# Two of eight weight tiles have their first four codebook steps summed on TensorE; two turns of x and the places of w_q move

## The chip, the cores and the metric

One NeuronCore of one Trainium2 chip runs the whole kernel. The metric is the device time of one execution in microseconds: 735.84 us, the median of three runs (735.67 to 736.85). PE is TensorE, DVE VectorE, ACT ScalarE, POOL GpSimd, SP the engine whose queue issues most DMAs.

## The reference

```python
x: (128, 64, 1024) f32;  codebook: (128,);  weight: (1024, 1024);  scale_log: (1024, 8, 1)
lora_delta = lora_B @ lora_A * (32.0 / 64)
cb = codebook / max(max(abs(codebook)), 1e-8)
scale = exp(scale_log)
normalized = (weight + lora_delta).reshape(1024, 8, 128) / scale
thresholds = (cb[:-1] + cb[1:]) * 0.5
quantized = cb[searchsorted(thresholds, normalized, side="left")]
w = (quantized - normalized) + normalized
w_eff = (w * scale).reshape(1024, 1024) + lora_delta
out = x + x @ w_eff.T
```

The codebook is random and not sorted, so the search visits only some thresholds. The kernel reduces it to a short list of pieces: a base value, and thresholds in rising order with the value that holds above each. All inputs are f32.

## The kernel before, in words

The weight is made in eight tiles t of 128 rows by 1024 columns; x @ w_eff.T is then computed over 8192 rows of x. Five engines run instruction lists that are written out by hand, in order, and wait for each other's semaphores; nothing is moved by a scheduler.

**Making one tile.** PE multiplies the two LoRA factors (`make_delta`, L881) into PSUM. DVE adds this to the raw weight (`add_delta`, L494) and scales it (`normalize`, L500). ACT keeps a copy of delta (`copy_delta`, L717) and fills w_q with the base value (`start_q`, L733). Then come the pieces: for k = 1 to 8 ACT makes a mask "normalized above threshold k" (`masks`, L745, four mask buffers) and DVE overwrites w_q with value k where it is set (`pick`, L535; the value lies in PSUM). Pieces from the ninth on go through a loop whose length is read from the data (`masks_rest`, L755; `pick_rest`, L546; here the value lies in SBUF); it runs once with these inputs. POOL finishes the tile in five steps (`finish`, L381 to L393: subtract, add, scale, add delta, add 1 on the diagonal, which brings in "x +") into w_eff. DVE does this for the last tile (L575 to L586). PE turns w_eff (`turn_w`, L898), ACT rounds the turned tile to its high half (`hi_of_w`, L721), DVE subtracts to get the low half (`lo_of_w`, L524).

**x.** A group is 256 rows of x. DVE turns it (`prepare_x`, L440), ACT makes its high half (`hi_of_x`, L711), POOL its low half (`split_resident`, L371). Four groups stay in SBUF while the weight is made.

**The sums.** Output block b (256 columns) needs weight tiles 2b and 2b + 1. It consists of eight units of 24 matmuls (`sum_up`, L913: high by high, high by low, low by high); ACT copies each unit out (`put_unit`, L727), SP stores it. Between the units PE turns later weight tiles; `turns_at` gives the unit behind which each turn stands, `puts_at` on ACT the tile and piece behind which each unit copy stands. Then come two more groups against all columns, and a loop over pairs of groups (L952 to L954) that uses seven products instead of eight, until the end.

**What sets the order around the change.** DVE's list is a loop over tiles: pieces 1 to 3, in every second tile the low half of an earlier one, piece 4, addition and scaling of the next tile, pieces 5 to 8, the loop of the rest. Four turns of x stand in tiles 0 and 2. w_q has two places that alternate, so tile t + 2 waits until POOL is done with tile t. Raw weights have three places; a load (`load_w`) waits until POOL has done the second step of the tile that lay there. The stores of units stand in the same SP queue as these loads.

Of the kernel before, what the change touches and what calls it, by code (L numbers as in the profile page):

```python
# [16 lines left out]
P = 128  # L17
ALU = mybir.AluOpType
# [16 lines left out]
def cond_residual_kernel(nc, x, codebook, weight, scale_log, lora_a, lora_b, out):  # L35
    I = x.shape[-1]
# [21 lines left out]
    FIXED = 8  # L58
    SG = NG - RES - STD
# [9 lines left out]
    with ExitStack() as ctx:  # L69
# [70 lines left out]
        value = sb("value", [P, 2])  # L140
        trips = sb("trips", [P, 1], I32)
# [35 lines left out]
        picked = sem("picked")  # L177
        q_less = sem("q_less")
# [54 lines left out]

        def turned_x(g):
            return x_t1[:] if g == 1 else x_t[:]
# [5 lines left out]
        def whole(t):  # L241
            parts = [w.rearrange("p (a c i) -> p a c i", a=Q, c=C) for w in (w_q[:, t % 2], delta[t % 3][:])]
            return w_eff[:].rearrange("p c a i -> p a c i"), *parts

        def scaled(t):
            sc = scale[:, t * GROUPS:(t + 1) * GROUPS].unsqueeze(2).broadcast_to([P, GROUPS, GSIZE])
            return w_q[:, t % 2].rearrange("p (g n) -> p g n", g=GROUPS), sc
# [10 lines left out]
        def _(sp):  # L258
# [39 lines left out]
            store_units(0, 4)  # L298
            load_w(6)
            store_units(4, 8)  # L300
            load_w(7)
            store_units(8, 16)
# [34 lines left out]
        def _(pool):  # L337
# [30 lines left out]
            pool.tensor_scalar(s_p2[:], s_k[:], 127.0, 8388608.0, ALU.add, ALU.mult).then_inc(powers_made, 1)  # L368
            def split_resident(g):
# [4 lines left out]
            def finish(t):  # L374
# [3 lines left out]
                q, n = w_q[:, t % 2], w_raw[:, t % 3]  # L378
# [43 lines left out]
        def _(dve):  # L422
# [103 lines left out]

            def pick(t, first, last):
                q = w_q[:, t % 2]
                for k in range(first, last + 1):
                    if k == 1:  # L530
                        dve.wait_ge(wq_set, t + 1)
                    else:
                        dve.wait_ge(piece_done, FIXED * t + k - 1)
                    dve.wait_ge(mask_made, FIXED * t + k)
# [3 lines left out]
            def pick_rest(t):  # L538
                q = w_q[:, t % 2]
                dve.wait_ge(piece_done, FIXED * (t + 1))  # L540
# [8 lines left out]
            for t in range(OT):  # L549
                pick(t, 1, 2 if t == 0 else 3)  # L550
                if t in (2, 4, 6):
                    lo_of_w(t - 2)
                if t == 0:
                    prepare_x(0)
                pick(t, 3 if t == 0 else 4, 4)
                if t < OT - 1:
                    add_delta(t + 1)
                    normalize(t + 1)
# [475 lines left out]
```

## Time and profile before

| what | value |
|---|---|
| median of three runs | 735.84 us (735.67 to 736.85) |
| profiled execution, its own time | 736.59 us |
| its span, first to last instruction | 734.8 us |
| PE busy | 670.9 us (91%) |
| DVE busy | 461.3 us (63%) |
| ACT busy | 264.7 us (36%) |
| POOL busy | 224.9 us (31%) |
| share of PE in the chain that ended last | 80% (DVE 10%, ACT 3%, POOL 2%) |
| mean granted clock of PE | 0.998 |

The span and the busy times belong to the one profiled execution; about 1.8 us of its time lie around the span. The shares are means over two unlike parts: the first 169 us, in which the weight is made, and the rest, in which PE multiplies almost without a gap. In the first part each engine's list has to be read tile by tile.

### The profile page before, as it was taken

Reading aid. Unit: us, or ns where it says so; the run is one execution under the profiler, and the core shown is the slowest. Engines: PE = TensorE matmul, PEld = TensorE weight load, DVE = VectorE, ACT = ScalarE, POOL = GpSimd, SP = SyncE. Lnnn points to the kernel's source line nnn. Section 1 sums busy time; section 2 is a strip of 40 time slices with the busy share of each in tenths; the row PEclk is TensorE's granted clock in tenths of the full one; section 3 lists DMA queues with packets and bytes.
Section 4 is the critical chain, followed back from the end, with each engine's and each line's share of the span. In section 5 each row is a group of like instructions: output and inputs, shape, how many; then the busy total and the mean of one; then the engine's idle time right before and its main releaser. Section 6 shows DMA issues by size and latency. Waiting matters only on the chain.

```text
span 734.8 us, 9624 instructions
## 1 busy us (share of the span) xinstructions
PE 670.9 (91%) x3250; PEld 558.6 (76%) x3250; DVE 461.3 (63%) x497; ACT 264.7 (36%) x336; POOL 224.9 (31%) x165
## 2 busy tenths in 40 slices
PE   3233989898999999999999999999999999999997
PEld 1011978898988888888888888888888888888886
DVE  6899999997943555555555555555555555555542
ACT  2777878843332222222222222222222222222210
POOL 2286756530011222222222222222222222222210
PEclk9999999999999999999999999999999999999999
DMA  9331121261611334433434434444444343333311
GB/s 199 92 78 36 44 66 58 53 150 42 139 58 50 103 106 114 110 100 105 114 114 114 114 114 114 114 114 114 114 114 114 114 114 112 104 106 100 93 58 57
DMA packets 50068, 72.19 MB, mean 98 GB/s; under 512 B 4672, under 2 KB 41664, under 8 KB 50048
## 3 DMA queue, kind: packets, MB, share of 16 engines
q1 hardware_dynamic: 48864, 71.84, 35.4%
q10 hardware_dynamic: 1184, 0.10, 0.1%
q8 instruction: 11, 0.18, 0.1%
q14 instruction: 9, 0.07, 0.0%
HBM read 38.37 MB, written 33.55 MB: 98 GB/s over the span
## 4 chain that ended last, share of the span: by engine, by line
PE 80%; DVE 10%; ACT 3%; issue 3%; POOL 2%; DMA 1%; DVEq 0%; ACTq 0%; POOLq 0%
PE acc L913 12%; PE p_delta L953 10%; PE p_delta L952 10%; PE p_delta L954 10%; PE p_turn L953 6%; PE acc L953 6%; PE acc L952 6%; PE p_turn L952 6%; PE acc L954 6%; PE p_turn L954 6%; DVE w_q L535 6%; ACT mask L745 2%; DVE w_q L546 1%; DMA s_log<-in_L_cond_scale_log_dram 1%; DVE w_raw L494 1%
## 5 line engine op out<-in xcount | busy, mean ns | idle before, releaser
L409 POOL TENSOR_TENSOR op_f_s<-op_f_a,op_f_b 128x512 f32<-128x512 f32 x26 | 33.6, 1292 | 407.5 <-DVE op_f_b L634 407.5
L815 ACT CAST op_hi_a<-op_f_a 128x1024 fp32r<-128x1024 f32 x26 | 27.4, 1053 | 272.9 <-DVE op_f_a L634 272.9
L913 PE MATMUL acc<-w_hi,x_hi 128*128 128x256 f32 (+1 forms) x320 | 94.7, 312 | 11.2 <-DVE w_lo L524 10.1
L913 PE MATMUL acc<-w_hi,x_lo 128*128 128x256 f32 (+1 forms) x320 | 93.4, 308 | 0.0
L913 PE MATMUL acc<-w_lo,x_hi 128*128 128x256 f32 (+1 forms) x320 | 93.3, 308 | 0.0
L535 DVE COPY_PREDICATED w_q<-mask,acc 128x1024 f32<-128x1024 uint16 x64 | 84.8, 1325 | 4.9 <-ACT mask L745 2.6
L952 PE MATMUL p_delta<-w_hi,op_hi_a 128*128 128x512 f32 x208 | 80.9, 389 | 0.0
L953 PE MATMUL p_delta<-w_lo,op_hi_a 128*128 128x512 f32 x208 | 80.9, 389 | 0.0
L954 PE MATMUL p_delta<-w_hi,op_lo_a 128*128 128x512 f32 x208 | 80.9, 389 | 0.0
L913 PEld LDWEIGHTS acc<-w_hi,x_hi 128*128 128x128 f32 x320 | 62.4, 195 | 18.1 <-DVE w_lo L524 11.2
L639 DVE TENSOR_TENSOR op_lo_a<-op_f_a,op_hi_a 128x1024 fp32r<-128x1024 f32 x26 | 31.9, 1226 | 66.1 <-POOL op_f_s L415 66.1
L745 ACT ACTIVATE mask<-w_raw,pieces 128x1024 bf16<-128x1024 f32 x64 | 71.3, 1152 | 4.0 <-DVE w_q L535 2.1
L815 ACT CAST op_hi_s<-op_f_s 128x512 fp32r<-128x512 f32 x78 | 48.4, 621 | 52.9 <-POOL op_f_s L409 25.0
L913 PEld LDWEIGHTS acc<-w_lo,x_hi 128*128 128x128 f32 x320 | 62.5, 195 | 2.5
L913 PEld LDWEIGHTS acc<-w_hi,x_lo 128*128 128x128 f32 x320 | 62.3, 195 | 2.5
L643 DVE TENSOR_TENSOR y_out<-y_out,acc 128x512 f32<-128x512 f32 x52 | 35.8, 688 | 44.6 <-PE acc L954 44.6
L643 DVE TENSOR_TENSOR u<-u,p_delta 128x512 f32<-128x512 f32 x26 | 17.9, 688 | 67.2 <-PE p_delta L954 67.2
L639 DVE TENSOR_TENSOR op_lo_s<-op_f_s,op_hi_s 128x512 fp32r<-128x512 f32 x78 | 53.3, 685 | 0.0
L643 DVE TENSOR_TENSOR y_out<-u,p_turn 128x512 f32<-128x512 f32 x52 | 35.6, 684 | 19.3 <-PE p_turn L954 19.3
L881 PE MATMUL p_delta<-a_sb,b_t 64*128 64x512 f32 x32 | 23.0, 856 | 25.3 <-ACT delta L717 23.2
L952 PEld LDWEIGHTS p_delta<-w_hi,op_hi_a 128*128 128x128 f32 x208 | 39.0, 188 | 8.1
L954 PEld LDWEIGHTS p_delta<-w_hi,op_lo_a 128*128 128x128 f32 x208 | 39.0, 188 | 8.1
(129 smaller groups left out, 1513.8 us busy)
## 6 DMA issues: line engine op xcount, KB each, us to landing
x_raw<-in_x_dram SPq DMA_DIRECT2D x120, 256.0 KB, 5.4
out_dram<-y_out SPq DMA_DIRECT2D x56, 512.0 KB, 2.7
w_raw<-in_L_cond_weight_dram SPq DMA_DIRECT2D x8, 512.0 KB, 3.6
out_dram<-y_out SPq DMA_DIRECT2D x32, 128.0 KB, 1.9
x_even<-in_x_dram SPq DMA_DIRECT2D x8, 256.0 KB, 6.7
y_out<-in_L_cond_lora_B_dram SPq DMA_DIRECT2D x1, 256.0 KB, 4.5
a_sb<-in_L_cond_lora_A_dram SPq DMA_DIRECT2D x1, 256.0 KB, 6.5
y_out<-in_condB_codebook_dram ACTq DMA_DIRECT2D x1, 64.0 KB, 4.8
```

The lines of the kernel that those rows point to most:

```text
L409: pool.tensor_tensor(s3, a11, s1, ALU.subtract).then_inc(s_made, 1)
L494: dve.tensor_tensor(n, n, p_delta[:], ALU.add).then_inc(delta_added, 1)
L535: dve.copy_predicated(q, mask[:, (t + k - 1) % 4].bitcast(U16), lists[:, NCB + k:NCB + k + 1].broadcast_to([P, I])).then_inc(piece_done, 1)
L639: dve.tensor_tensor(op_lo[k, i][:], op_f[k, i][:], op_hi[k, i][:].bitcast(F32), ALU.subtract).then_inc(op_lo_ready, 1)
L643: dve.tensor_tensor(out, a, b, op).then_inc(merged, 1)
L745: act.activation(mask[:, (t + k - 1) % 4], n, ACT.Relu, bias=pieces[:, 0, k:k + 1]).then_inc(mask_made, 1)
L815: act.copy(op_hi[k, i][:], op_f[k, i][:]).then_inc(op_hi_ready, 1)
L881: ins = pe.matmul(p_delta[:, k:k + H], b_t[:, t * P:(t + 1) * P], a_sb[:, k:k + H], start=True, stop=True)
L913: ins = pe.matmul(dst, xs, ws, start=first, stop=last)
L952: pe.matmul(bank, xh[:, c], hi[:, c], start=opens and c == 0, stop=False, skip_group_check=not opens)
L953: pe.matmul(bank, xh[:, c], lo[:, c], start=False, stop=False, skip_group_check=not opens)
L954: ins = pe.matmul(bank, xl[:, c], hi[:, c], start=False, stop=c == KH - 1, skip_group_check=not opens)
```

## The change

In tiles 0 and 1 the first four pieces are no longer copied one by one. POOL takes the four rises from one value to the next and splits each into three bf16 parts; ACT makes twelve 128x128 bf16 matrices with these parts on the diagonal (step_w). DVE compares the normalized tile with the four thresholds (`steps_of`, 0 or 1 in bf16), PE multiplies the comparisons by the diagonals and sums them up in PSUM, 24 matmuls of 512 columns a tile (`sum_steps`), and ACT's `start_q` writes w_q as that sum plus the base value. Pieces 5 to 8 and the rest follow as before. Tiles 2 to 7 keep the old way.

Beside that: x groups 2 and 3 are turned in tiles 2 and 3 instead of 0 and 2; w_q has four places for tiles 0 to 3; the low halves, unit copies, stores and the last three turns of w move by some places. Cut to the core:

```diff
+    SUMMED = 4
+    SUMMED_TILES = 2
...
+        step_mask = [at(f"step_mask{i}", [P, SUMMED, I], kb, BF16) for i, kb in enumerate((8, 40))]
+        step_w = at("step_w", [P, 3, SUMMED, P], 24, BF16)
-        w_q = at("w_q", [P, 2, I], 140)
+        w_q = [at(f"w_q{i}", [P, I], kb) for i, kb in enumerate((140, 144, 56, 60))]
...
@@ POOL
+            pool.wait_ge(pieces_ready, 1)
+            then(pool.tensor_tensor(rise[:], pieces[:, 1, 1:SUMMED + 1], pieces[:, 1, 0:SUMMED], ALU.subtract))
+            for part in range(2):
+                then(pool.tensor_copy(rise_bf[:, part], rise[:]))
+                then(pool.tensor_tensor(rise[:], rise[:], rise_bf[:, part], ALU.subtract))
+            then(pool.tensor_copy(rise_bf[:, 2], rise[:]))
+            pool.tensor_copy(rise_parts[:], rise_bf[:]).then_inc(rise_ready, 1)
...
-                if t in (0, 2):
-                    split_resident(2 + t // 2)
+                if t in (1, 2):
+                    split_resident(1 + t)
@@ DVE
+                dve.wait_ge(normalized, t + 1)
+                for k in range(SUMMED):
+                    dve.tensor_scalar(step_mask[t % 2][:, k], w_raw[:, t % 3], pieces[:, 0, k + 1:k + 2], 0.0,
+                                      ALU.add, ALU.is_gt).then_inc(step_made, 1)
...
+            steps_of(0)
+            next_tile(0)
+            steps_of(1)
+            prepare_x(0)
+            prepare_x(1)
+            pick(0, 5, FIXED)
+            rest_of(0)
+            next_tile(1)
+            pick(1, 5, FIXED)
+            rest_of(1)
+            for t in range(SUMMED_TILES, OT):
+                pick(t, 1, 2)
+                if t < RES:
+                    prepare_x(t)
+                pick(t, 3, 4)
+                if t < OT - 1:
+                    next_tile(t)
+                if t in (4, 6):
+                    lo_of_w(t - 2)
+                pick(t, 5, 5)
+                if t == 2:
+                    lo_of_w(0)
+                pick(t, 6, 7)
+                if t == 2:
+                    lo_of_w(1)
+                pick(t, FIXED, FIXED)
+                if t in (4, 6):
+                    lo_of_w(t - 1)
+                rest_of(t)
@@ ACT
-                if t >= 2:
-                    act.wait_ge(q_whole, t - 1)
-                act.copy(w_q[:, t % 2], pieces[:, 1, 0:1].broadcast_to([P, I])).then_inc(wq_set, 1)
+                if t >= 4:
+                    act.wait_ge(q_whole, t - 3 if t < 6 else t - 1)
+                if t < SUMMED_TILES:
+                    act.wait_ge(summed, t + 1)
+                    act.activation(q_of(t)[:], acc[:, 0:2].rearrange("p a n -> p (a n)"), ACT.Identity,
+                                   bias=pieces[:, 1, 0:1]).then_inc(wq_set, 1)
...
+            copy_delta(0)
+            act.wait_ge(rise_ready, 1)
+            for k in range(SUMMED):
+                for part in range(3):
+                    ins = act.activation(step_w[:, part, k], ident[:], ACT.Copy, scale=rise_parts[:, part, k:k + 1])
+                ins.then_inc(step_w_ready, 1)
+            masks(0, 5, FIXED)
+            copy_delta(1)
             start_q(0)
+            hi_of_x(0, 1)
+            hi_of_x(1, 2)
+            masks_rest(0)
+            masks(1, 5, 5)
+            start_q(1)
+            masks(1, 6, 7)
+            copy_delta(2)
+            masks(1, FIXED, FIXED)
+            masks_rest(1)
@@ PE
+            def sum_steps(t):
+
+                if t:
+                    pe.wait_ge(wq_set, t)
+                for k in range(SUMMED):
+                    if t == 0:
+                        pe.wait_ge(step_w_ready, k + 1)
+                    pe.wait_ge(step_made, SUMMED * t + k + 1)
+                    for part in range(3):
+                        for h in range(2):
+                            ins = pe.matmul(acc[:, h], step_w[:, part, k], step_mask[t % 2][:, k, h * H:(h + 1) * H],
+                                            start=k == 0 and part == 0, stop=k == SUMMED - 1 and part == 2)
+                ins.then_inc(summed, 1)
...
             make_delta(1)
+            sum_steps(0)
             make_delta(2)
+            sum_steps(1)
+            make_delta(3)
             turn_w(0)
-            make_delta(3)
             turn_w(1)
-            turns_at = {3: 2, 7: 3, 11: 4, 15: 5, 20: 6, 23: 7}
+            pe.wait_ge(wq_set, SUMMED_TILES)
+            turns_at = {3: 2, 7: 3, 11: 4, 14: 5, 19: 6, 21: 7}
```

On DVE, at the start of the weight tiles (L494 and L500 are the addition and scaling of the next tile, L440 a turn of x, L546 the rest), the list before reads

```order
L535 COPY_PREDICATED w_q<-mask,acc 128x1024 x2
L440 STREAM_TRANSPOSE x_t<-x_even 128x8x8x32
L535 COPY_PREDICATED w_q<-mask,acc 128x1024 x2
L494 TENSOR_TENSOR w_raw<-w_raw,p_delta 128x1024
L500 TENSOR_TENSOR w_raw<-w_raw,acc 128x1024
L440 STREAM_TRANSPOSE x_t_71<-x_raw 128x8x8x32
L535 COPY_PREDICATED w_q<-mask,acc 128x1024 x4
L440 STREAM_TRANSPOSE x_t<-x_even 128x8x8x32
```

and after the change

```order
L564 TENSOR_SCALAR step_mask_59<-w_raw,pieces 128x1024 x4
L525 TENSOR_TENSOR w_raw<-w_raw,p_delta 128x1024
L531 TENSOR_TENSOR w_raw<-w_raw,acc 128x1024
L564 TENSOR_SCALAR step_mask_60<-w_raw,pieces 128x1024 x4
L471 STREAM_TRANSPOSE x_t<-x_even 128x8x8x32
L471 STREAM_TRANSPOSE x_t_77<-x_raw 128x8x8x32
L576 COPY_PREDICATED w_q_63<-mask,acc 128x1024 x4
```

The comparisons of both tiles now stand ahead of both turns of x and of the first copy, and the third turn has left this place.

On ACT, after the list of pieces is copied (L733 fills w_q, L717 copies delta, L745 is a mask, L711 the high half of x), the list before reads

```order
L733 COPY w_q<-pieces 128x1024
L745 ACTIVATE mask<-w_raw,pieces 128x1024
L717 COPY delta_63<-p_delta 128x1024
L745 ACTIVATE mask<-w_raw,pieces 128x1024 x3
L711 CAST x_hi_51<-x_t 128x2048
L745 ACTIVATE mask<-w_raw,pieces 128x1024 x4
```

and after the change

```order
L775 COPY delta_69<-p_delta 128x1024
L841 ACTIVATE step_w<-ident,rise_parts 128x128 x12
L809 ACTIVATE mask<-w_raw,pieces 128x1024 x4
L775 COPY delta_70<-p_delta 128x1024
L793 ACTIVATE w_q_63<-acc,pieces 128x1024
L769 CAST x_hi_51<-x_t 128x2048
L769 CAST x_hi_52<-x_t_77 128x2048
```

Delta 0 is copied first, and the high halves of x stand behind the w_q that waits for PE's sum.

On PE, ahead of output block 0 (L881 is delta, L898 a turn of w_eff), the list before reads

```order
L881 MATMUL p_delta<-a_sb,b_t 128x512 x4
L898 MATMUL p_turn<-ident,w_eff 128x128 x8
L881 MATMUL p_delta<-a_sb,b_t 128x512 x2
L898 MATMUL p_turn<-ident,w_eff 128x128 x8
L913 MATMUL acc<-w_hi,x_hi_51 128x256
```

and after the change

```order
L960 MATMUL p_delta<-a_sb,b_t 128x512 x2
L1005 MATMUL acc<-step_mask_59,step_w 128x512 x24
L960 MATMUL p_delta<-a_sb,b_t 128x512 x2
L1005 MATMUL acc<-step_mask_60,step_w 128x512 x24
L960 MATMUL p_delta<-a_sb,b_t 128x512 x2
L977 MATMUL p_turn<-ident,w_eff 128x128 x16
```

The two sums stand between the deltas, so delta 2 comes behind the first sum and delta 3 behind the second.

## Rows read from the trace of the kernel before

**Rows 1.** The chain that ended last, in order of time: start us, us, what
```profile
140.22 16.14 PE acc L913 x120
...
165.88 0.89 PE p_turn L898 x8
...
169.11 66.85 PE acc L913 x384
...
236.42 0.23 PE p_delta L954
```

**Rows 2.** Timeline of DVE: start us, us, engine, line, operation; [idle before <- what ended it]
```profile
39.33 3.98 DVE L546 COPY_PREDICATED w_q<-mask,value 128x1024 f32<-128x1024 uint16 x1
43.53 5.34 DVE L535 COPY_PREDICATED w_q<-mask,acc 128x1024 f32<-128x1024 uint16 x4 [0.21 <-DVE w_q L546]
...
91.83 1.73 DVE L546 COPY_PREDICATED w_q<-mask,value 128x1024 f32<-128x1024 uint16 x1 [0.58 <-DVE w_q L535]
...
162.68 0.29 DVE L586 TENSOR_TENSOR w_eff<-w_eff,ident 128x128 f32<-128x128 f32 x1
```

**Rows 3.** Busy time by stretch, tiles 0 to 3 (us, count of instructions)
```profile
core 0: us, PE busy (x) PEld busy (x) DVE busy (x) ACT busy (x) POOL busy (x), PEclk, DMA share, GB/s
18.20:43.52 25.32, 7.56 (x8) 2.33 (x8) 23.02 (x15) 21.18 (x20) 9.08 (x2) 1.00 0.29 68
43.52:59.06 15.54, 4.00 (x11) 2.57 (x12) 14.55 (x11) 11.87 (x13) 13.93 (x6) 1.00 0.42 102
59.06:77.90 18.84, 8.41 (x36) 6.22 (x35) 18.22 (x14) 13.35 (x15) 9.44 (x5) 1.00 0.08 28
77.90:93.70 15.80, 14.71 (x111) 13.23 (x110) 14.74 (x11) 13.59 (x17) 14.18 (x7) 1.00 0.16 51
```

**Rows 4.** Timeline of DVE, the narrow operations on tables
```profile
11.70 0.21 DVE L481 TENSOR_SCALAR column<-y_out,number 128x1 f32<-128x1 f32 x1
...
12.14 0.28 DVE L483 TENSOR_SCALAR y_out<-ident,column 128x128 f32<-128x128 f32 x1
```

**Rows 5.** Timeline of DVE and ACT, the first tile
```profile
15.27 1.21 DVE L494 TENSOR_TENSOR w_raw<-w_raw,p_delta 128x1024 f32<-128x1024 f32 x1
...
16.99 1.22 DVE L500 TENSOR_TENSOR w_raw<-w_raw,acc 128x1024 f32<-128x1024 f32 x1
...
19.30 0.99 ACT L717 COPY delta<-p_delta 128x1024 f32<-128x1024 f32 x1
...
29.74 2.31 DVE L440 STREAM_TRANSPOSE x_t<-x_raw 128x2048 f32<-128x2048 f32 x1
...
35.65 1.89 ACT L711 CAST x_hi<-x_t 128x2048 fp32r<-128x2048 f32 x1
```

**Rows 6.** Timeline of PE, delta and the sum of lists
```profile
13.04 1.22 PE L887 MATMUL acc<-y_out,ones 128*128 128x256 f32 x2
...
20.34 3.78 PE L881 MATMUL p_delta<-a_sb,b_t 64*128 64x512 f32 x4 [6.08 <-ACT delta L717]
...
77.53 1.98 PE L881 MATMUL p_delta<-a_sb,b_t 64*128 64x512 f32 x4
```

**Rows 7.** Busy time by stretch: the start of output block 0, later in it, the start of block 2
```profile
73.00:76.00 3.00, 2.80 (x13) 2.80 (x14) 3.00 (x3) 3.00 (x5) 0.00 (x0) 1.00 0.00 0
79.50:83.50 4.00, 4.00 (x34) 4.00 (x34) 3.93 (x4) 4.00 (x5) 3.84 (x3) 1.00 0.02 4
140.00:146.00 6.00, 5.78 (x35) 5.78 (x36) 5.16 (x5) 6.00 (x8) 2.47 (x2) 0.72 0.18 47
```

**Rows 8.** Timeline of POOL: two splits, two of a tile's finish steps
```profile
37.62 4.53 POOL L371 TENSOR_TENSOR x_lo<-x_t,x_hi 128x2048 fp32r<-128x2048 f32 x1 [6.12 <-ACT x_hi L711]
43.52 2.37 POOL L381 TENSOR_TENSOR w_q<-w_q,w_raw 128x1024 f32<-128x1024 f32 x1 [1.38 <-DVEq L569]
...
50.38 2.36 POOL L390 TENSOR_TENSOR w_eff<-w_q,delta 128x1024 f32<-128x1024 f32 x1
```

**Rows 9.** DMA issues of the page: KB each, median us to landing
```profile
w_raw<-in_L_cond_weight_dram SPq DMA_DIRECT2D x8, 512.0 KB, 3.6
```

More of the change, by code:

```diff
@@ L177, in cond_residual_kernel @@
         picked = sem("picked")
+        rise_ready = sem("rise_ready")
+        step_w_ready = sem("step_w_ready")
+        step_made = sem("step_made")
+        summed = sem("summed")
         q_less = sem("q_less")
@@ L232, in cond_residual_kernel, with q_of @@
         c21, c22 = y_out[:, 1, 0:H], y_out[:, 1, H:O]
+        def q_of(t):
+            return w_q[t] if t < 4 else w_q[t % 2]
         def turned_x(g):
@@ L241, in whole @@
         def whole(t):
-            parts = [w.rearrange("p (a c i) -> p a c i", a=Q, c=C) for w in (w_q[:, t % 2], delta[t % 3][:])]
+            parts = [w.rearrange("p (a c i) -> p a c i", a=Q, c=C) for w in (q_of(t)[:], delta[t % 3][:])]
             return w_eff[:].rearrange("p c a i -> p a c i"), *parts
@@ L246, in scaled, with summed_pieces, copied @@
             sc = scale[:, t * GROUPS:(t + 1) * GROUPS].unsqueeze(2).broadcast_to([P, GROUPS, GSIZE])
-            return w_q[:, t % 2].rearrange("p (g n) -> p g n", g=GROUPS), sc
+            return q_of(t)[:].rearrange("p (g n) -> p g n", g=GROUPS), sc
+        def summed_pieces(t):
+            return SUMMED if t < SUMMED_TILES else 0
+        def copied(t):
+            return FIXED * t - SUMMED * min(t, SUMMED_TILES)
         def rest(more, t, k):
@@ L377, in finish @@
                     pool.wait_ge(scale_ready, 1)
-                q, n = w_q[:, t % 2], w_raw[:, t % 3]
+                q, n = q_of(t)[:], w_raw[:, t % 3]
                 wg, sc = scaled(t)
@@ L538, in pick_rest @@
             def pick_rest(t):
-                q = w_q[:, t % 2]
-                dve.wait_ge(piece_done, FIXED * (t + 1))
+                q = q_of(t)[:]
+                dve.wait_ge(piece_done, copied(t + 1))
                 with dve.Fori(0, more) as i:
@@ L547, in pick_rest, with rest_of @@
                                         value[:, 0:1].broadcast_to([P, I])).then_inc(rest_done, 1)
[L549 to L558, printed above, removed]
-                if t == 0:
-                    prepare_x(1)
-                pick(t, 5, FIXED - 1)
-                if t in (2, 4, 6):
-                    lo_of_w(t - 1)
-                pick(t, FIXED, FIXED)
-                if t in (0, 2):
-                    prepare_x(2 + t // 2)
+            def rest_of(t):
                 pick_rest(t)
@@ L569, in _, with next_tile @@
                 dve.nop(nofuse=True).then_inc(picked, 1)
+            def next_tile(t):
+                add_delta(t + 1)
+                normalize(t + 1)
+            steps_of(0)
[27 more added lines that the diff above has]
+                rest_of(t)
             dg, one = diagonal(OT - 1)
-            q, n = w_q[:, (OT - 1) % 2], w_raw[:, (OT - 1) % 3]
+            q, n = q_of(OT - 1)[:], w_raw[:, (OT - 1) % 3]
             wg, sc = scaled(OT - 1)
```

60 lines of the change are left out of this document (34 added, 26 removed).

## The prediction

> **What bounds the kernel now.** I read the chain of waits first. From 169.11 us to the end it is almost only TensorE at work, so what happens before counts only by how much earlier that stretch can begin. What the chain shows ahead of it [rows 1]: output block 2 from 140.22, the turn of the last weight tile at 165.88, a gap while ACT and DVE split that tile into high and low halves, block 3 from 169.11. A unit is 24 matmuls; three of them take 8.64 us, 2.88 each, and a 512-column matmul takes 0.23. The last w_eff was ready at 162.97 [rows 2], three microseconds before TensorE came to it, so TensorE was the later one at that place; but block 2 had waited for the low half of tile 5, and the chain runs back from there along DVE.
>
> The windows, which end where POOL begins to finish the next tile, show why [rows 3]: DVE is busy 23.02 of 25.32, 14.55 of 15.54, 18.22 of 18.84 and 14.74 of 15.80 us. The weights are a DVE pipeline. A lead that DVE wins in tiles 0 and 1 travels down eight tiles; TensorE work put into the same stretch is free as long as it is not late.
>
> **DVE in the first two tiles.** Eight predicated copies go: four cost 5.34 us, 1.33 each [rows 2], so 10.7 us. Eight comparisons of 128x1024 come. No row has one. The nearest are the operation itself at 1 and at 128 columns, 0.21 and 0.28 us [rows 4]: 0.07 us for 127 columns makes 0.77 us at 1024, about 0.7 from start to start. The upper bound is a sum of two such tiles, 1.21 [rows 5]; I take 0.7, the row of the same operation.
>
> Tile 0 is normalised at 18.2 as before [rows 5]; its four comparisons need no mask from ACT and end at 21.0. Now ACT copies delta 0 right behind the addition (16.5 to 17.4; 0.99 us [rows 5]) instead of at 19.30, so TensorE makes delta 1 by 17.5 + 3.8 = 21.3 [rows 6]. Addition and scaling of tile 1 end at 23.9, its comparisons at 26.7, the two turns of x (2.25 each [rows 5]) at 31.2, four copies at 36.5. The loop that takes the rest needs another 0.58 to begin [rows 2]: its copy is due at 37.1.
>
> **TensorE in the first two tiles.** It gets 2 x 24 matmuls of 512 columns. From 73.2 to 76 there are 13 matmuls of 256 columns in 2.80 us, one every 0.215; from 79.5 to 83.5 there are 34 in 4.00, one every 0.118 [rows 7]: the 1.2 and the 2.4 GHz level. The clock column shows 1.00 for both, so for the early part the spacing is the evidence. At 512 columns that is 0.43 and 0.23 [rows 1]. Delta and the turns of w_eff had not raised the clock before: delta 1 took 3.78 us, against 1.98 at 77.53 [rows 6]. I take the same 2.8 to 2.9 us at the low level: 7 x 0.43 + 17 x 0.23 = 6.9 us, so tile 0 is summed at 28.3. Bounds: 5.5 us (26.9) and 10.3 us (31.7). ACT adds the base value (about 1.1 us, as the copy of delta) by 29.4, under DVE's turns. The second sum, behind delta 2, ends at 28.3 + 3.8 + 5.5 = 37.6 at the latest and its w_q at 38.7; DVE asks for it at 44.3, so it is covered by 5.6 us. Twelve small ACT scalings and seven tiny POOL operations make the weights. Even at 0.4 us each the twelve end by 22.5, and the sum asks for the last three of them only after its first 18 matmuls, four microseconds after 21.3.
>
> **POOL takes part of the gain back.** ACT rounds x group 0 from 29.4 (1.89 us [rows 5]) and group 1 by 33.1. POOL's two splits, 4.53 each [rows 8], then run 31.4 to 35.9 and 36.0 to 40.5. In the trace the rest's copy, which reads mask and value from SBUF, issued at 39.33, took 3.98 us and ended 1.2 after POOL's split ended at 42.15 [rows 2, 8]; the copies whose value lies in PSUM run at 1.33 beside POOL. So the copy due at 37.1 stands still until 40.5 and ends at 41.7; tile 0 is picked at 41.9, against 43.52 [rows 8]. This is most of what the change could have won. The Trainium skill (SBUF — State Buffer, section "Who interferes with whom") has the same as a rule: the port pair that DVE shares with GpSimd is held for a whole instruction, and whoever issues second blocks. By the rule alone the comparisons, as a two-port operation, could block as well; no row here shows that. They would meet nothing: POOL has no work between 18 and 31.
>
> POOL finishes tile 0 from 41.9; its fourth step comes 6.86 us after the first and takes 2.36 [rows 8], so 48.8 to 51.1. DVE adds and scales tile 2 to 44.3, makes four copies to 49.7, and its rest, due at 50.3, waits for that step: 52.3. Tile 2 starts at 52.5. The window of before starts it at 59.06 [rows 3]: a lead of 6.5 us.
>
> **Down the pipeline.** Tile 2 keeps its work, but the turn of x that hid the 0.58 has moved up, and the low half of tile 1 waits some 0.5 for its turn: lead 5.4. Tile 3 gets that turn (2.25) and loses a block of 0.4 by POOL (1.73 us against the 1.33 of other copies [rows 2]), as it now reaches the rest after the split: 3.5. In tiles 4 and 6 a low half stands between last copy and rest and hides the 0.58: 4.05 and 4.6. The last w_eff comes at 162.97 - 4.6 = 158.4.
>
> The last turn now stands two units earlier. Is TensorE there in time? The low half of tile 5 moves behind one more copy (1.35), so block 2 starts at 140.22 - 4.05 + 1.35 = 137.5; six units and one turn (0.89) make 155.7, or 157.4 if it begins as slowly as before (granted clock 0.72 in its first 6 us [rows 7], 1.7 us lost). So TensorE waits, turns to 159.4, does two units, and block 3 begins at 165.2; its low half is ready by 162 (x turned to 160.7, then 1.2), so the old gap is gone. Against 169.11 that is 3.9 us. Moved w_q places, store order and unit copies cost nothing that I can find: each unit copy comes after its unit in this schedule, and the loads of weights 3 to 7, 3.6 us from issue to landing [rows 9], arrive at least 4 us ahead of their addition. Should block 2 gain or lose a low stretch, up to 1.7 us either way is covered by the wait for w_eff.
>
> **Sum:** the profiled execution took 736.59 us; less 3.9 that is 732.7. The median, 735.84, is 0.75 below that execution, so I forecast **732.0**.
>
> **Rivals.**
> 1. *The rest slips between the splits* (0.18). If the first sum ends 1.2 us later than I say, the first split still runs when the rest is due. It would then go next, at 37.0 to 38.3, and tile 2 starts near 49.0. POOL ends finishing tile 1 only at 62.4, which costs about 2 us of the lead of 10; 7 of it reach the end: 729.5. For it: a margin of 1.2 us only. Against: nothing shows who goes first when the port comes free. The shared-port page of the skill says that the one that issues first holds it, which fits.
> 2. *The saving is eaten* (0.17). If comparisons cost 1.13 apart, DVE is 3.4 us later at the turns, and the splits move along: the rest ends at 44.1, lead at the end 1.9, gain 1.2: 734.6. If TensorE stays low through both sums (31.7; second sum 45.8, its w_q 46.9), tile 2 starts at 55.8 and the gain is 0.5: 735.3. Against: a sum of 24 long matmuls is denser than anything ahead of 73 us, and the narrow rows speak for 0.7.
> 3. *TensorE becomes the bound, slower* (0.13). In the trace a lone pair of matmuls took 1.22 us, 0.61 each [rows 6]. If the 48 run so, unoverlapped with their weight loads, the first sum ends at 36.0, the second at 54.4, tile 2 starts at 62.9 and the last w_eff is 5.7 late. The early turn then makes it worse, for two units that used to run before it now stand behind it: block 3 begins at w_eff + 6.75, thus 6.4 late: 742.2. It decides from 0.51 us for each matmul on. Generally the gain is the lead at the last w_eff less 0.65: with no lead the kernel is slower. Against: 0.43 apart at the low level in the only dense stretch that shows it.
>
> **Chances.** Main case 0.52, rivals 0.18, 0.17 and 0.13. A measurement can tell about 0.2%, 1.5 us, from no change. Main case and rival 1 are faster by more, 0.70; rival 2 within, 0.17; rival 3 slower, 0.13. The range takes in the first three with their bounds, 729.0 to 736.5, and leaves the third out. Within the main case I expect 730.5 to 733.5.
>
> **What would show it.** Comparisons near 0.75 us; the sum of tile 0 done near 28 and of tile 1 before 38; the rest of tile 0 stretched to some 4.6 us and ending with POOL's second split; POOL's first finish near 41.9, the second near 52.5; block 0 from about 69.3 (73.20 before), block 2 from 137.5, the last turn waiting for w_eff near 158.4, block 3 without a gap near 165. I am wrong if the rest of tile 0 ends by 39, if DVE waits for w_q of tile 0 or 1, or if the last turn waits for TensorE and not for DVE.

## The result, and the profile after

The changed kernel took 733.16 us, the median of eight runs (731.87 to 735.82); the kernel before, in eight runs beside them, took 736.18. The medians differ by 3.0 us; the ratio of all runs, 0.9964 with an interval of 0.9952 to 0.9977, makes it 2.65 us. Forecast was 732.0 against 735.84, 3.8 less. A second comparison of the same two kernels (`again`, below) gave 734.49 against 736.55, a ratio of 0.997 [0.9958, 0.9982]. The profiled execution of the change took 735.82 us, its span 734.0, against 736.59 and 734.8 before.

DVE's timeline after the change, its columns as in [rows 2]: the comparisons, the copies and the rest of tile 0, the rest of tile 1, the start of tile 2, the addition of tile 6, the last w_eff.

```profile
18.83 2.74 DVE L564 TENSOR_SCALAR step_mask<-w_raw,pieces 128x1024 bf16<-128x1024 f32 x4
...
31.64 5.38 DVE L576 COPY_PREDICATED w_q<-mask,acc 128x1024 f32<-128x1024 uint16 x4
37.47 5.41 DVE L587 COPY_PREDICATED w_q<-mask,value 128x1024 f32<-128x1024 uint16 x1 [0.45 <-DVE w_q L576]
...
51.42 2.03 DVE L587 COPY_PREDICATED w_q<-mask,value 128x1024 f32<-128x1024 uint16 x1 [0.60 <-DVE w_q L576]
53.67 2.69 DVE L576 COPY_PREDICATED w_q<-mask,acc 128x1024 f32<-128x1024 uint16 x2 [0.23 <-DVE w_q L587]
...
114.02 1.22 DVE L525 TENSOR_TENSOR w_raw<-w_raw,p_delta 128x1024 f32<-128x1024 f32 x1 [0.95 <-PE p_delta L960]
...
159.99 0.29 DVE L644 TENSOR_TENSOR w_eff<-w_eff,ident 128x128 f32<-128x128 f32 x1
```

Four comparisons take 2.74 us, about 0.68 apart. The rest of tile 0 takes 5.41 us, longer than the 3.98 of before [rows 2], and ends at 42.88. POOL's timeline shows what ran beside it; it answers to [rows 8].

```profile
32.72 9.01 POOL L402 TENSOR_TENSOR x_lo<-x_t,x_hi 128x2048 fp32r<-128x2048 f32 x2 [16.12 <-ACT x_hi L769]
43.09 2.36 POOL L412 TENSOR_TENSOR w_q<-w_q,w_raw 128x1024 f32<-128x1024 f32 x1 [1.36 <-DVEq L593]
...
52.37 1.35 POOL L424 TENSOR_TENSOR w_eff<-w_eff,ident 128x128 f32<-128x128 f32 x1
53.69 2.37 POOL L412 TENSOR_TENSOR w_q<-w_q,w_raw 128x1024 f32<-128x1024 f32 x1
```

The two splits run without a pause from 32.72 to 41.73. The rest was issued at 37.47, just behind the start of the second one (32.72 + 4.5), and ended 1.15 after that split: about the length of one copy. POOL's last step on tile 0 (L424) took 1.35 us here and takes 0.45 on tile 1; the rest of tile 1 stood in wait during the step ahead of it and went first. Tile 2 starts on DVE at 53.67, against 59.15 before.

PE's timeline has the sums, which no row of before has, and three places further on: the first unit of output block 1, delta 6 behind it, the last turn.

```profile
21.88 7.82 PE L1005 MATMUL acc<-step_mask,step_w 128*128 128x512 bf16 x24
...
31.54 5.35 PE L1005 MATMUL acc<-step_mask,step_w 128*128 128x512 bf16 x24
...
106.25 0.58 PE L992 MATMUL acc<-w_hi,x_hi 128*128 128x256 f32 x1 [4.38 <-DVE w_lo L555]
...
111.67 2.24 PE L960 MATMUL p_delta<-a_sb,b_t 64*128 64x512 f32 x4
...
160.34 1.97 PE L977 MATMUL p_turn<-ident,w_eff 128*128 128x128 f32 x8 [2.51 <-DVE w_eff L644]
```

The first sum takes 7.82 us, the second 5.35. At the end the last turn waits 2.51 us for DVE's w_eff, as forecast, but then takes 1.97 us instead of 0.89 [rows 1]. The clock column, the last but two, shows its level there. Busy time by stretch, columns as in [rows 3]:

```profile
105.00:110.00 5.00, 3.75 (x17) 3.75 (x18) 4.74 (x5) 5.00 (x6) 2.40 (x1) 0.54 0.09 31
...
160.00:165.00 5.00, 4.66 (x28) 4.66 (x29) 4.08 (x4) 1.01 (x1) 0.00 (x0) 0.66 0.00 0
165.00:170.00 5.00, 5.00 (x44) 5.00 (x43) 4.93 (x3) 0.75 (x2) 0.00 (x0) 1.00 0.11 36
```

Between 160 and 165 us the granted clock is 0.66 of full speed, a mixture of 1.2 and 2.4 GHz, behind those 2.51 us in which PE stood still. From the end of the turn the chain is one piece, with no gap ahead of block 3:

```profile
162.31 72.88 PE acc L992 x432
```

### The profile page after: what moved, and what is told of

It reads as the page before. It is cut to its first block, busy times and chain, and to the rows that moved or that the text cites. A ratio compares the mean times of both kernels' runs of the same rounds, so it can differ in the third digit from the quotient of the medians.

```text
span 734.0 us, 9728 instructions
## 1 busy us (share of the span) xinstructions
PE 684.8 (93%) x3298; PEld 566.1 (77%) x3298; DVE 458.4 (62%) x497; ACT 260.0 (35%) x340; POOL 226.8 (31%) x172
## 4 chain that ended last, share of the span: by engine, by line
PE 82%; DVE 10%; issue 3%; ACT 2%; DMA 1%; POOL 1%; DVEq 0%; ACTq 0%
PE acc L992 13%; PE p_delta L1048 10%; PE p_delta L1050 10%; PE p_delta L1049 10%; PE acc L1048 6%; PE p_turn L1048 6%; PE acc L1050 6%; PE p_turn L1050 6%; PE p_turn L1049 6%; PE acc L1049 6%; DVE w_q L576 5%; DVE w_q L587 1%; ACT mask L809 1%; PE p_delta L960 1%; DMA s_log<-in_L_cond_scale_log_dram 1%
## 5 line engine op out<-in xcount | busy, mean ns | idle before, releaser
L440 POOL TENSOR_TENSOR op_f_s<-op_f_a,op_f_b 128x512 f32<-128x512 f32 x26 | 33.6, 1291 | 409.6 <-DVE op_f_b L692 409.6
L576 DVE COPY_PREDICATED w_q<-mask,acc 128x1024 f32<-128x1024 uint16 x56 | 74.4, 1328 | 2.7 <-DVE w_q L587 1.4
L809 ACT ACTIVATE mask<-w_raw,pieces 128x1024 bf16<-128x1024 f32 x56 | 61.6, 1149 | 1.6 <-DVEq L593 1.0
L1049 PEld LDWEIGHTS p_delta<-w_lo,op_hi_a 128*128 128x128 f32 x208 | 39.0, 188 | 8.1
```

The source lines that it names most:

```text
L440: pool.tensor_tensor(s3, a11, s1, ALU.subtract).then_inc(s_made, 1)
L576: dve.copy_predicated(q, mask[:, (t + k - 1) % 4].bitcast(U16), lists[:, NCB + k:NCB + k + 1].broadcast_to([P, I])).then_inc(piece_done, 1)
L809: act.activation(mask[:, (t + k - 1) % 4], n, ACT.Relu, bias=pieces[:, 0, k:k + 1]).then_inc(mask_made, 1)
L1049: pe.matmul(bank, xh[:, c], lo[:, c], start=False, stop=False, skip_group_check=not opens)
```

## The experiments

All times are medians in us; the kernel before, run beside them, had medians of 736.2 to 736.7, so that they can be set side by side. "Last w_eff" is its end in the profiled execution, and the last column is the span from there on. The kernel before ends its w_eff at 162.97 [rows 2], 571.8 ahead of its end.

| run | median | ratio [interval] | span | last w_eff | span less last w_eff |
|---|---|---|---|---|---|
| the change | 733.16 | 0.9964 [0.9952, 0.9977] | 734.0 | 160.28 | 573.7 |
| again | 734.49 | 0.9970 [0.9958, 0.9982] | 731.0 | 158.68 | 572.3 |
| turn23 | 732.44 | 0.9942 [0.9930, 0.9954] | 732.2 | 158.66 | 573.5 |
| value_psum | 729.93 | 0.9913 [0.9900, 0.9927] | 726.7 | 154.39 | 572.3 |
| no_sums | 735.44 | 0.9983 [0.9973, 0.9993] | 734.0 | 160.18 | 573.8 |
| before_value_psum | 733.20 | 0.9953 [0.9939, 0.9967] | 732.4 | 160.64 | 571.8 |
| no_sums_psum | 735.00 | 0.9977 [0.9966, 0.9988] | 733.4 | 161.07 | 572.3 |
| delta6 | 735.98 | 0.9989 [0.9981, 0.9998] | 735.0 | 161.17 | 573.8 |
| psum_delta6_turn23 | 731.05 | 0.9922 [0.9909, 0.9934] | 730.4 | 157.01 | 573.4 |
| hold_split | 731.37 | 0.9933 [0.9918, 0.9949] | 729.4 | 157.06 | 572.3 |
| psum_turn23 | 729.25 | 0.9902 [0.9884, 0.9919] | 726.9 | 154.66 | 572.2 |
| one_part | 731.81 | 0.9929 [0.9913, 0.9946] | 731.5 | 157.64 | 573.9 |
| sums_twice | 735.99 | 0.9990 [0.9976, 1.0004] | 734.6 | 160.80 | 573.8 |

**The clock at the end: again.** No edit.

> The changed kernel once more, unaltered, for a second trace. In the first one the rest of tile 0 issued 0.2 us after POOL's first split of x had ended, stood behind the second and took 5.41 us; its span was 734.0, while seven other runs of the same kernel lie between 730.1 and 733.3. Theory S (which of POOL's two splits the rest meets decides): a trace with a span under 732 shows the rest of tile 0 ending near 38.5 and tile 2 begun by 50.5; one with a span over 733 shows it ending near 42.9. Theory C (the clock decides): the rest ends near 42.9 in both, and the shorter span has fewer microseconds at the 1.2 GHz level around 105 to 112 or 160 to 164. Median 732.5 to 734.

Its profiled execution spans 731.0 us, 3.0 less than the first one; tile 0 is normalised half a microsecond earlier, the last w_eff comes 1.6 earlier. DVE, the rest of tile 0 and the start of tile 2:

```profile
36.98 4.69 DVE L587 COPY_PREDICATED w_q<-mask,value 128x1024 f32<-128x1024 uint16 x1 [0.45 <-DVE w_q L576]
...
52.46 2.68 DVE L576 COPY_PREDICATED w_q<-mask,acc 128x1024 f32<-128x1024 uint16 x2 [0.23 <-DVE w_q L587]
```

and PE's last turn:

```profile
158.74 1.09 PE L977 MATMUL p_turn<-ident,w_eff 128*128 128x128 f32 x8 [2.50 <-DVE w_eff L644]
```

The rest stands behind the second split here too (it began near 36.0 and ended at 40.5), and so theory S is out. Of the 3.0 us between the two spans 1.6 lie ahead of the last w_eff: the first sum took 7.06 us here and 7.82 in the first trace, and the splits began at 31.48 instead of 32.72. The other 1.4 lie behind it, where the clock comes in, as theory C has it: the turn takes 1.09 us instead of 1.97. The median, 734.49, came out above the 732.5 to 734 that was expected.

In the last column of the table the kernels with the early turn have two values, 572.3 and 573.7 to 573.9, and nothing between. The larger ones are those whose clock column falls to 0.66 to 0.71 in the five microseconds around the last turn; the others show 1.00 there, as `again` does:

```profile
158.00:163.00 5.00, 4.26 (x36) 4.27 (x37) 4.92 (x5) 1.27 (x2) 0.00 (x0) 1.00 0.06 19
```

Of the 20 runs of the changed kernel nine have a mean granted clock of 0.972 and took 731.9 to 733.3 us, eleven 0.969 and took 734.2 to 735.8. The means lie 2.3 us apart. That the last turn makes all of this difference is not shown, as a mean clock does not say where the low stretch lies; between the two traces it makes 1.4.

**The port: value_psum and hold_split.** In tiles 0 and 1 DVE first copies the value of the rest into a column of PSUM:

```diff
+                    if t < 2:
+                        dve.tensor_copy(rest_value, value[:, 0:1]).then_inc(rest_put, 1)
+                        dve.wait_ge(rest_put, rest(more, t, i))
-                                        value[:, 0:1].broadcast_to([P, I])).then_inc(rest_done, 1)
+                                        (rest_value if t < 2 else value[:, 0:1]).broadcast_to([P, I])).then_inc(rest_done, 1)
```

> In tiles 0 and 1 the value of the rest is first copied to PSUM by DVE (one column, about 0.25 us), so that the rest's copy has only its mask in SBUF. Theory L (the rest stands behind POOL's whole instruction because both of its inputs lie in SBUF): the rest takes 1.3 us in both tiles instead of 5.41 and 2.03; tile 2 begins near 49 instead of 53.7, then the weights of tile 1 wait for POOL (its second finish ends near 61.3), and the last w_eff comes 2.5 to 4 us earlier: 729 to 731. Rival (POOL slows any DVE copy at that place, or the mask alone is enough): 5 us in tile 0 again, 733.

The other way to part them leaves the operand where it is and moves POOL's second split:

```diff
                 pool.wait_ge(xhi_ready, g + 1)
+                if g == 1:
+                    pool.wait_ge(picked, 1)
```

> The changed kernel with GpSimd's second split (x group 1) held until tile 0 is picked, so that the rest of tile 0 meets the first split only. Theory L (the rest is late because the second split holds it, and VectorE's lead is what counts): the rest ends 1.4 to 1.7 us after it is due, near 38.5 us; GpSimd's finish of tiles 0 and 1 does not start earlier (near 42.5 and 52.5, its own work follows without a pause), but VectorE reaches tile 2 some 3.5 us earlier; the last w_eff comes 2 to 3.5 us earlier and the time is 730.5 to 732, against 734.5 and 733.2 for the two comparisons of the unaltered changed kernel. Rival N (GpSimd, later by its own pause, bounds the first tiles): 733.5 to 735.

DVE in value_psum, the rest of tiles 0 and 1 and the start of tile 2:

```profile
37.02 1.32 DVE L593 COPY_PREDICATED w_q<-mask,acc 128x1024 f32<-128x1024 uint16 x1
...
47.17 1.31 DVE L593 COPY_PREDICATED w_q<-mask,acc 128x1024 f32<-128x1024 uint16 x1
48.71 2.69 DVE L578 COPY_PREDICATED w_q<-mask,acc 128x1024 f32<-128x1024 uint16 x2 [0.23 <-DVE w_q L593]
```

POOL in value_psum, the two splits, which ran while DVE made the first of these copies:

```profile
30.83 9.06 POOL L404 TENSOR_TENSOR x_lo<-x_t,x_hi 128x2048 fp32r<-128x2048 f32 x2 [13.95 <-ACT x_hi L775]
```

The same places on DVE in hold_split:

```profile
36.93 1.30 DVE L589 COPY_PREDICATED w_q<-mask,value 128x1024 f32<-128x1024 uint16 x1 [0.45 <-DVE w_q L578]
...
46.80 2.10 DVE L589 COPY_PREDICATED w_q<-mask,value 128x1024 f32<-128x1024 uint16 x1 [0.60 <-DVE w_q L578]
49.12 2.66 DVE L578 COPY_PREDICATED w_q<-mask,acc 128x1024 f32<-128x1024 uint16 x2 [0.23 <-DVE w_q L589]
```

POOL in hold_split, the second split and the first finish step of tiles 0 and 1:

```profile
38.44 4.54 POOL L404 TENSOR_TENSOR x_lo<-x_t,x_hi 128x2048 fp32r<-128x2048 f32 x1 [1.78 <-DVEq L595]
42.93 2.38 POOL L414 TENSOR_TENSOR w_q<-w_q,w_raw 128x1024 f32<-128x1024 f32 x1
...
53.54 2.38 POOL L414 TENSOR_TENSOR w_q<-w_q,w_raw 128x1024 f32<-128x1024 f32 x1
```

Either way the rest of tile 0 takes 1.3 us instead of 4.69 to 5.41: theory L holds twice. The copy with its value in PSUM ran while a split ran; the one with its value in SBUF ran as fast once no split was beside it. value_psum wins 3.2 to 4.6 us over the two medians of the changed kernel. hold_split wins less, though tile 2 starts only 0.4 us later in it: POOL, with its pause ahead of the second split, begins tile 1 at 53.54 (49.55 in value_psum), and the last w_eff is 2.7 us later. Rival N has a part in it.

**What the sums are worth: no_sums, no_sums_psum, before_value_psum.** DVE copies all eight pieces in tiles 0 and 1 again, the rest of the change stays:

```diff
-    SUMMED_TILES = 2
+    SUMMED_TILES = 0
-            steps_of(0)
+            pick(0, 1, 4)
-            steps_of(1)
-            pick(1, 5, FIXED)
+            pick(1, 1, FIXED)
```

> The summing alone undone: pieces 1 to 4 of tiles 0 and 1 copied again, eight more copies on DVE and eight more masks on ACT, no comparisons, no sums on TensorE; the order of x, the four w_q places and the turns stay as changed. If the sums are the gain: DVE reaches tile 2 near 58.5 (59.15 before, 53.7 changed), the last w_eff comes near 165, and as the last turn stands two units early block 3 begins after 171: 737 to 740, slower than before. Rival (the order alone is the gain): 732 to 734.

Both theories missed: it took 735.44, between the 737 to 740 of the one and the 732 to 734 of the other. DVE, the rest of tiles 0 and 1:

```profile
37.71 1.42 DVE L579 COPY_PREDICATED w_q<-mask,value 128x1024 f32<-128x1024 uint16 x1 [0.45 <-DVE w_q L568]
...
53.09 1.31 DVE L579 COPY_PREDICATED w_q<-mask,value 128x1024 f32<-128x1024 uint16 x1 [0.60 <-DVE w_q L568]
```

POOL, the two splits and the first finish step:

```profile
33.42 10.07 POOL L394 TENSOR_TENSOR x_lo<-x_t,x_hi 128x2048 fp32r<-128x2048 f32 x2 [20.05 <-ACT x_hi L760]
43.45 2.36 POOL L404 TENSOR_TENSOR w_q<-w_q,w_raw 128x1024 f32<-128x1024 f32 x1
```

Here the rest was issued while the *first* split ran (33.42 to about 37.9). It ran when that split ended, 1.42 us in all, and the second split was late by it: 10.07 us for two that take 9.04. Without sums the copy came late enough, relative to the splits, to lose only 0.1 us. The same edit as in value_psum was then put on this kernel and on the kernel before.

> The changed kernel with its summing undone (VectorE copies all eight steps in tiles 0 and 1, early turns and w_q places kept) and with the value of the rest in PSUM in tiles 0 and 1. Beside the changed kernel with that value in PSUM (729.9) it gives what the sums are worth where no port wait hides it. Theory W (the sums are worth what VectorE saves, the port wait ate it): as the rest of tile 0 already slipped between the two splits without sums, the PSUM value gains little here; tile 1 is picked near 54 us against 49.5, and the time is 734 to 735.5, so the sums are worth 4 to 5 us. Rival R (the order of work in the first tiles, not the sums, makes the gain): tile 1 is picked before 52 us and the time is under 732.

> The kernel before with one thing altered: in tiles 0 and 1 VectorE first copies the value of the rest's step (128x1) into PSUM, so that the rest's predicated copy reads only its mask from SBUF. It prices the port wait in the kernel before. Theory L (the rest stands still while GpSimd splits x, and the saving travels down the tiles): the rest of tile 0 takes 1.4 us instead of 3.98, VectorE is 2.6 us ahead from there, tile 2 starts near 56.5 us instead of 59.06, block 2 and the last w_eff come up to 2.6 us earlier, and the time is near 734, 2 to 3 us under the kernel before. Rival S (splits bound the first finish anyway): GpSimd's first finish moves only from 43.5 to 42.2, later waits eat the rest, and the time is 735.5 to 736.5.

DVE in before_value_psum, the rest of tile 0, which took 3.98 us before [rows 2]:

```profile
39.85 1.32 DVE L552 COPY_PREDICATED w_q<-mask,acc 128x1024 f32<-128x1024 uint16 x1
```

Theory L holds in the kernel before as well, and wins 3.5 us by the medians, 2.4 between the two profiled spans, where it said 2 to 3. The medians make a table by themselves (736.6 stands for the kernel before, 734.5 or 733.2 for the change):

| | value in SBUF | value in PSUM |
|---|---|---|
| kernel before | 736.6 | 733.2 |
| change without sums | 735.4 | 735.0 |
| change | 734.5, 733.2 | 729.9 |

With the wait for POOL out of the way the sums are worth 5.1 us; with it, 1.0 to 2.3. Theory W holds. The rest of the change, without the sums, wins 1.2 us on the kernel before, where the rest of tile 0 lost 2.65 (3.98 against 1.33, [rows 2]) and now loses 0.1; with the value in PSUM it costs 1.8 beside before_value_psum, of which the spans show 1.0: the last w_eff is 0.4 later, and 0.6 lies behind it. Which part of the new order costs this was not tested.

**TensorE's price: one_part and sums_twice.** The first leaves out the two lower bf16 parts, the second goes over all steps twice, the second pass overwriting the first:

```diff
-                    for part in range(3):
+                    for part in range(1):
...
-                for k in range(SUMMED):
+                for k in (*range(SUMMED), *range(SUMMED)):
```

> The changed kernel with 8 matmuls instead of 24 in each sum; it leaves out the two lower bf16 parts of each step's value. Theory M (the first sum sets when ScalarE may round x, that sets GpSimd's splits, and those set the end of the rest of tile 0): the sum of tile 0 takes 3.5 to 4 us and ends near 25.5 us, the rounding then waits for VectorE's turn of x alone, the splits start at most 1.3 us earlier than in the changed kernel, the rest of tile 0 ends 0.5 to 1.3 us earlier, and the time is 0.5 to 1.3 us under the changed kernel's. Rival C (the sum is covered whole): no more than 0.3 us. If the sums cause the low clock at block 1 and at the last turn, those stretches change as well.

> The changed kernel with each sum made twice over (48 matmuls instead of 24 for each tile, the second pass overwriting the first). It prices TensorE time on the path of the first tiles. By the prediction's working, the first sum then ends 5.4 to 6.5 us later, near 35 us; VectorE waits some 4.5 us for w_q of tile 0, GpSimd's splits start near 37.5 us. Theory G (what is lost at tile 2 travels down, and the early turn costs its price): tile 2 starts near 58 us, the last w_eff is 4 to 5 us later than in the changed kernel, and the time is 738 to 739, slower than the kernel before. Rival F (the rest then meets the splits at another place and loses less there): 735.5 to 737.

one_part, PE's first sum:

```profile
21.41 3.60 PE L1005 MATMUL acc<-step_mask,step_w 128*128 128x512 bf16 x8
```

POOL in one_part:

```profile
31.07 9.02 POOL L402 TENSOR_TENSOR x_lo<-x_t,x_hi 128x2048 fp32r<-128x2048 f32 x2 [14.48 <-ACT x_hi L769]
41.45 2.35 POOL L412 TENSOR_TENSOR w_q<-w_q,w_raw 128x1024 f32<-128x1024 f32 x1 [1.36 <-DVEq L593]
```

sums_twice, PE's two sums (48 matmuls each; the trace holds 47 records):

```profile
21.20 12.68 PE L1005 MATMUL acc<-step_mask,step_w 128*128 128x512 bf16 x47
...
35.72 10.53 PE L1005 MATMUL acc<-step_mask,step_w 128*128 128x512 bf16 x47
```

DVE in sums_twice, copies and rest of tiles 0 and 1, tile 2:

```profile
35.06 5.41 DVE L576 COPY_PREDICATED w_q<-mask,acc 128x1024 f32<-128x1024 uint16 x4 [4.03 <-ACT w_q L793]
40.93 1.69 DVE L587 COPY_PREDICATED w_q<-mask,value 128x1024 f32<-128x1024 uint16 x1 [0.45 <-DVE w_q L576]
...
47.44 5.40 DVE L576 COPY_PREDICATED w_q<-mask,acc 128x1024 f32<-128x1024 uint16 x4 [2.13 <-ACT w_q L793]
...
55.10 2.67 DVE L576 COPY_PREDICATED w_q<-mask,acc 128x1024 f32<-128x1024 uint16 x2 [0.23 <-DVE w_q L587]
```

A first sum shorter by 3.5 to 4.2 us moves the splits by 0.4 us against `again` (31.48) and 1.65 against the first profile (32.72), and the rest with them; from there DVE's turn of x sets ScalarE's rounding, not the sum. That is theory M, in the trace. The median is 1.4 to 2.7 us under the changed kernel's two, over the 0.5 to 1.3 that M said. DVE no longer waits for delta 6 in it; how much of the surplus is that and how much the clock stays open. The low stretches at block 1 and at the last turn are in its trace as well, so long sums are not what brings them. With the sums twice DVE waits 4.03 and 2.13 us for w_q, but its rest then falls into the first split (1.69 us instead of 4.69 or more), and the kernel is as fast as the one before: rival F, not the 738 to 739 of theory G.

**The last turn and delta 6: turn23, delta6 and two mixtures.** The edits are `21: 7` to `23: 7` in turns_at, and `8: 6` to `7: 6` in deltas_at.

> The last turn of w back behind unit 23, all else as changed. Theory C (TensorE stands 2.5 us before the early turn, drops to 1.2 GHz there and pays about 1 us in the turn and 1 in unit 22): without the pause units 22 and 23 run on at the high level, the turn comes near 164, a gap of 2.3 us for the halves follows, and block 3 begins near 167: 0.5 to 2 us faster than the changed kernel's slow trace, equal to its median, 732 to 733.5. My prediction's view (the early turn is worth the gap of 3 us): 734.5 to 736.

> The changed kernel with the value of the rest in PSUM (tiles 0 and 1) and the last turn two units later, where the kernel before had it; delta 6 stays. Theory T (both gains add): 728 to 729. Rival Q (the late turn saves only what a low stretch of the clock costs at the early one, and has one as often itself): 729.5 to 730.5, as with the value in PSUM alone (729.9).

The late turn is not slower: 732.44 against 734.49, and 729.25, between theories T and Q, against 729.93 with overlapping intervals. The 734.5 to 736 that followed from the prediction's view missed. At equal clock the two places differ by 0.1 us behind the last w_eff (572.2 and 572.3). The early turn by itself wins nothing here: it moves the wait, from ahead of block 3, where PE stands still for 2.36 us in turn23, to ahead of the turn, where it stands 2.51.

Theory C had the time right, but its cause is not shown. With the late turn PE stood still in another place, and there, too, the clock fell in some executions: the first two lines below are turn23, block 3's first matmul behind that wait and the stretch around it, the third is the same stretch of psum_turn23.

```profile
165.19 0.58 PE L992 MATMUL acc<-w_hi,x_hi 128*128 128x256 f32 x1 [2.36 <-DVE w_lo L555]
...
163.00:168.00 5.00, 2.81 (x13) 2.81 (x14) 4.02 (x3) 1.43 (x3) 0.00 (x0) 0.68 0.16 52
...
159.00:164.00 5.00, 2.81 (x23) 2.81 (x24) 4.02 (x3) 1.43 (x3) 0.00 (x0) 1.00 0.16 52
```

The last column of the table has the same two values for late turns, 573.4 to 573.5 with a low stretch and 572.2 without. Five of the six runs of turn23 have the mean clock of 0.972, against four of twelve of `again` beside them; so few runs do not show that the late turn makes the low stretch rarer.

> The changed kernel with TensorE's product for delta 6 one place earlier, in its gap before output block 1 instead of behind that block's first unit. Theory D (VectorE's wait for that product costs the end what it lasts): the wait of 0.64 to 0.95 us ahead of the addition in tile 6 is gone, the last w_eff comes 0.6 to 0.9 us earlier, and the time is 0.6 to 0.9 us under the unaltered changed kernel (734.5 in its own comparison), 733.6 to 733.9. Rival E (later waits for GpSimd and the mask take it back): the last w_eff moves by under 0.3 us and the time stays at 734.5.

> The changed kernel with the value of the rest in PSUM (tiles 0 and 1), delta 6 in the gap before block 1, and the last turn two units later, where the kernel before had it. Theory T (a late last turn keeps TensorE supplied while the last w_eff is made, as it gained 2 us on the changed kernel alone): block 3 follows block 2 with no wait for w_eff, and the time is 728 to 729. Rival Q (with the last w_eff near 154.4 us the early turn is on time as well): 729.5 to 730.5, the same as with the value in PSUM alone (729.9).

All four theories missed. delta6 shows why the place is no better. PE:

```profile
106.72 3.78 PE L960 MATMUL p_delta<-a_sb,b_t 64*128 64x512 f32 x4 [5.39 <-ACT delta L775]
```

and DVE's copies behind it:

```profile
117.08 4.08 DVE L576 COPY_PREDICATED w_q<-mask,acc 128x1024 f32<-128x1024 uint16 x3 [0.99 <-ACT mask L809]
...
123.79 1.35 DVE L576 COPY_PREDICATED w_q<-mask,acc 128x1024 f32<-128x1024 uint16 x1 [0.70 <-ACT mask L809]
126.00 4.05 DVE L576 COPY_PREDICATED w_q<-mask,acc 128x1024 f32<-128x1024 uint16 x3 [0.87 <-ACT mask L809]
```

Delta 6 waits for ACT to copy delta 5, which comes only at 106.7; it then takes 3.78 us at the low clock, and block 1 starts behind it. DVE's old wait is gone, but now it waits 0.99, 0.70 and 0.87 us for masks from ACT, and the last w_eff comes 2.5 us later than in `again`, 0.7 of which were there at tile 2 already (53.14 against 52.46). The pair with the value in PSUM says the same: 157.01 against 154.66, with 0.4 at tile 2 (49.46 against 49.08). What the wait of 0.64 to 0.95 us costs by itself these two cannot tell.

The fastest kernels are value_psum and psum_turn23, 6.6 and 7.2 us under the kernel before, which the intervals don't tell apart.

## Why the prediction was right, and where not

The path that it drew is the one that the traces show. In `again`, the trace at the better clock, most places lie within half a microsecond of the forecast.

- **Comparisons** were forecast 0.7 apart and are 0.68; the bound of 1.21 was not needed.
- **The first sum** was to be done by 28.3 and was by 29.70, in `again` by 28.46. It runs at the low level first and then at the high one, as told from the spacing of its matmuls, which narrows near 26.5 us (25 in `again`). The second was done by 36.9 (bound 37.6), well ahead of DVE at 45.5.
- **The rest of tile 0** was to stand behind the second split and end at 41.7; it ended at 42.88, and at 41.67 in `again`. The Trainium skill (SBUF — State Buffer, "Who interferes with whom") says that the shared ports are held for a whole instruction and that the one that issues second blocks; the traces agree, with 5.41 us where the split had just begun, 4.28 in one_part where it had less left, and 1.42 where the first split was about to end. The same section of the Trainium skill says that a DVE instruction with at most one SBUF input, outside the modes in which it takes both port pairs, does not contend with GpSimd; here the copy with its value in PSUM took 1.3 us beside a running split.
- **Tile 2** was forecast at 52.5 and came at 53.67 and 52.46, **block 0** at 69.3 and came at 70.29 and 69.05, **block 2** at 137.5 and came at 139.44 and 137.84.
- **The lead on its way down** was to be 5.4, 3.5, 4.05 and 4.6. By the starts of POOL's finishing of tiles 2 to 4 and 6 it was 4.46, 2.86, 3.38 and 2.68 in the first profile and 5.71, 4.09, 4.63 and 4.29 in `again`.
- **The last turn** waited for w_eff, until 160.28 and 158.68 where 158.4 was forecast, and block 3 followed without a gap.
- **The general rule** was gain = lead at the last w_eff less 0.65. At full clock the subtraction measures 0.5 (572.3 against 571.8), in every early-turn kernel without the low stretch: 8.58 of lead gave 8.1 us of span, 4.29 gave 3.8, 1.90 gave 1.4. With the low stretch it is 1.9 to 2.1.

Four things were wrong.

First, the clock at the last turn. "Should block 2 gain or lose a low stretch, up to 1.7 us either way is covered by the wait for w_eff" looked at the stretch before the wait. There it held: the low stretch of before (0.72 [rows 7]) is gone from block 2, which shows 1.00 from 140 to 146 us in both traces. But a low stretch came behind the wait, at a place that nothing covers, and cost 1.4 us in the first trace. The nine runs at the better mean clock average 732.7, 3.5 to 3.8 under the kernel before, and so have the forecast gain; the eleven others average 735.0 and have 1.0 to 1.6 of it. The medians follow from how many there were of each: five of eight runs at the better clock in the first comparison, four of twelve in the second. That the first came nearer to the forecast is luck. The base of the forecast, 735.84, was also low: the later medians of the kernel before are 736.2 to 736.7, so the gain is a fairer test than the time.

Second, the early turn. That "the old gap is gone" holds for the gap ahead of block 3, but nearly the same time is spent ahead of the turn; turn23, without the early turn, is not slower.

Third, DVE's wait of 0.95 us (0.64 in `again`) for delta 6 at 114.02 was not foreseen: block 1's first unit took 5.4 us at the low clock and delta 6 stood behind it.

Fourth, the rivals' prices. "*The rest slips between the splits*" did not happen in the changed kernel, but no_sums and sums_twice show that a rest that is issued during the first split does go next. Its gain was put too high: hold_split, with tile 2 at 49.12 as that rival has it, kept a lead of 5.9, not 7. "*TensorE becomes the bound*" was never reached, with 0.27 us a matmul in the longest sums on record (12.68 for 47) against the 0.51 from which it decides. What those sums cost was less than theory G had from the same working, as they push the rest into the first split: of DVE's 6.2 us of waits only 2.6 reach tile 2 (55.10 against 52.46).

## What to carry to other kernels

What a copy with both inputs in SBUF loses to the shared port is what is left of the GpSimd instruction that runs when it is issued, here 0.1 to 4.1 us for the same copy; a change that shifts one engine by a microsecond can gain or lose that, so look for the overlap first and remove it (a 128x1 value moved to PSUM was worth 3.5 us on the kernel before, where this whole change was worth 2.1 to 3.0). A saving on a pipeline's engine is then the lead that arrives at the last handover, and it pays to write the rule for that handover and test it. Where TensorE stands still at such a handover, its clock can be low right behind it, whichever of two places the wait is moved to.

## What the runs showed that was not expected

- Who goes next when the shared port comes free: the waiting DVE went ahead of GpSimd's next instruction each time (second split 1.0 us late in no_sums and sums_twice, L424 1.35 us instead of 0.45 in the change).
- A stand of 2.5 us on TensorE was followed by a granted clock of 0.66 in one execution and of 1.00 in another of the same kernel, with 1.4 us between them. A stand of 2.36 us in the kernels with the late turn was followed by 0.68 in one and 1.00 in another. What decides stays open.
- The clock rose within the first sum of 24 long bf16 matmuls, near 26 us, but deltas and turns between 45 and 66 us ran at the low level again (3.77 and 1.97 us), and a second low stretch came at block 1, where the kernel before had none. It is there without sums too (the first matmul of block 1 took 0.58 us in no_sums, 0.39 in the kernel before), behind 4.4 us in which PE stood still instead of 2.5; the sums are not its cause.
